# State space layer: the scan over tokens replaced by token-major tiles of 128 with decays split over seven levels of token pairs

## What was changed

The phase now works on 32 tiles of 128 tokens with the tokens on the partitions and the 256 inner channels along the row. There is no scan. A pair of tokens inside a tile is assigned to one of seven levels by the highest bit in which their numbers differ; at each level the decay between them is a factor of the earlier token times a factor of the later one. For each tile TensorE forms the logarithms of nine factors (seven levels, to the end, from the start) as fp32r products with constant 0/1 matrices, a high and a low part each; ScalarE takes their exponentials; VectorE masks the B-C products of the tile for all levels, multiplies the input by the factors (drives), multiplies the level results by the factors (weigh), sums nine terms with one reduction, and carries the state; TensorE multiplies masks and drives, two levels to a PSUM bank. TensorE works one tile ahead with the factors. The preparation of the next two chunks of 512 tokens and the end of the last one lie between these units; GpSimd has only a few operations a chunk. The biases are folded into matmuls, silu is made of Tanh. The expert weights are now loaded at the start of `moe_a`, one expert after the other.

```diff
             if make:
+                for e in range(N_FFN):
+                    for i, weight in enumerate(("ffn_w1", "ffn_w2")):
+                        sp.dma_start(raw[i][:, e * FF:(e + 1) * FF], w[weight][:, e * FF:(e + 1) * FF]).then_inc(loaded[e], 16)
                 sp.dma_start(small[:], w["ffn_small"]).then_inc(s["smalls"], 16)
...
                     act.wait_ge(filed[(e - 1) % NBUF], 16 * ((e - 1) // NBUF))
+                act.wait_ge(loaded[e], 32)
                 t = slice(e * FF, (e + 1) * FF)
...
             if make:
-                act.wait_ge(loaded, 32)
                 split_w(0)
...
+LEVELS = 7
+TO_END, FROM_START = LEVELS, LEVELS + 1
+FACTORS = LEVELS + 2
+NTILE = TOK // P
+TILES = SEQ // P
+PER = CH // P
+
...
+def tree_constants():
+    t = np.arange(P)
+    reach = np.zeros((FACTORS, P, P), np.float32)
+    for r in range(P):
+        p = (t // SCAN_CHUNK == r // SCAN_CHUNK) & (t <= r)
+        for k in range(LEVELS):
+            low = (t >> k) & 1 == 0
+            mid = ((t >> (k + 1)) << (k + 1)) + (1 << k)
+            inside = np.where(low, (r > t) & (r < mid), (r >= (t >> k) << k) & (r <= t))
+            reach[k] += p[:, None] * inside[None, :]
+        reach[TO_END] += p[:, None] * (r > t)[None, :]
+        reach[FROM_START] += p[:, None] * (r <= t)[None, :]
+    whole = reach[FROM_START][:, P - 1:]
+    s, t2 = t[:, None], t[None, :]
+    pairs = np.stack([((s >> (k + 1)) == (t2 >> (k + 1))) & ((s >> k) & 1 == 0) & ((t2 >> k) & 1 == 1) for k in range(LEVELS)]).astype(np.float32)
+    return {"m_reach": np.concatenate([reach.transpose(1, 0, 2).reshape(P, FACTORS * P), np.repeat(whole, 2, axis=1)], axis=1),
+            "m_pairs": pairs.transpose(1, 0, 2).reshape(P, LEVELS * P)}
 
 
...
-                    dve.wait_ge(s["drive"], k + 1)
-                    for h in range(NH):
-                        start = carry[:, h, n:n + 1] if g else 0.0
-                        dve.tensor_tensor_scan(state[n % 2][:, h, :], decay[g][:, h, :], drive[n % 2][:, h, :], start, ALU.mult, ALU.add).then_inc(s["state"], 1)
-                    if n == 0 and not first:
-                        take_sum(c - 1, 1 - g)
-                    dve.wait_ge(s["c_bank"], k + 1)
-                    after(dve, s["summed"], k - 1)
-                    dve.wait_ge(s["state"], (k + 1) * NH)
-                    dve.tensor_tensor(part[n % 2][:], state[n % 2][:], bank_c[:].unsqueeze(1).to_broadcast([P, NH, CH]), ALU.mult).then_inc(s["part"], 1)
...
+            def project(c, q):
+                if q == 0:
+                    pe.wait_ge(s["xn"], c + 1)
+                    if c == 0:
+                        pe.wait_ge(s["weights"], 1)
+                        pe.wait_ge(s["bias_r"], 1)
+                        pe.wait_ge(s["ones2"], 1)
+                else:
+                    pe.wait_ge(s["silu"], c * PER + q)
+                src = xn[c // 2 % 2]
+                t0 = c % 2 * CH + q * P
+                pe.matmul(bank_x[:, 0:INNER], ones2[:], bias_r[:], start=True, stop=False)
+                for j in range(CONV):
+                    pe.matmul(bank_x[:, 0:INNER], src[:, t0 + j:t0 + j + P], w_conv[:, j, :], start=False, stop=j == CONV - 1)
+                pe.matmul(bank_x[:, INNER:], src[:, t0 + CONV - 1:t0 + CONV - 1 + P], w_z[:], start=True, stop=True).then_inc(s["xz"], 1)
...
+            def exponents(i, unit):
+                c, q = tile_of(i)
+                n = i * UNITS + unit
+                if unit == 0 and q == 0:
+                    pe.wait_ge(s["dta_hi"], c + 1)
+                    pe.wait_ge(s["dta_lo"], c + 1)
+                    if c == 0:
+                        pe.wait_ge(s["reach"], 1)
+                after(pe, s["factor"], n - 1)
+                hi, lo = dta_hi[c % 2][:, q, :], dta_lo[c % 2][:, q, :]
+                for k in range(2 * unit, min(2 * unit + 2, FACTORS)):
+                    out = bank_s[n % 2][:, (k - 2 * unit) * INNER:(k - 2 * unit + 1) * INNER]
+                    pe.matmul(out, reach[:, k * P:(k + 1) * P], hi, start=True, stop=False)
+                    m = pe.matmul(out, reach[:, k * P:(k + 1) * P], lo, start=False, stop=True)
+                if unit == UNITS - 1:
+                    for h in range(2):
+                        out = bank_s[n % 2][:, INNER + 2 * h:INNER + 2 * h + 2]
+                        pe.matmul(out, hi[:, h * P:(h + 1) * P], reach[:, FACTORS * P:], start=True, stop=False)
+                        m = pe.matmul(out, lo[:, h * P:(h + 1) * P], reach[:, FACTORS * P:], start=False, stop=True)
+                m.then_inc(s["s"], 1)
...
+            def answers(i, unit):
+                c, q = tile_of(i)
+                n = i * Y_UNITS + unit
+                if unit == 0:
+                    pe.wait_ge(s["gram"], i + 1)
+                    pe.wait_ge(s["u"], c + 1)
+                after(pe, s["prod"], n - 1)
+                pe.wait_ge(s["drive"], i * W_OPS + unit + 1)
+                for at in range(2):
+                    k = 2 * unit + at
+                    out = bank_y[n % 2][:, at * INNER:(at + 1) * INNER]
+                    if k < LEVELS:
+                        rhs = u[c % 2][:, q, :] if k == 0 else drive[i % 2][:, k - 1, :]
+                        m = pe.matmul(out, gram[i % 2][:, k, :], rhs, start=True, stop=True)
+                    else:
+                        if not first(i):
+                            pe.wait_ge(s["stateT"], states(i))
+                        rhs = no_state if first(i) else stateT[i % 2]
+                        m = pe.matmul(out, c_rows[c % 2][:, q * P:(q + 1) * P], rhs[:], start=True, stop=True)
+                m.then_inc(s["y"], 1)
...
+            def gains(i):
+                c, q = tile_of(i)
+                if final(i):
+                    return
+                pe.wait_ge(s["drive"], (i + 1) * W_OPS)
+                pe.wait_ge(s["gram"], i + 2)
+                pe.wait_ge(s["bc_copied"], c + 1)
+                for h in range(2):
+                    m = pe.matmul(bank_m[:, P + h * N_STATE:P + (h + 1) * N_STATE], drive[i % 2][:, LEVELS - 1, h * P:(h + 1) * P],
+                                  bc[c % 2][:, q, 0:N_STATE], start=True, stop=True)
+                m.then_inc(s["ds"], 1)
...
+            def turn_state(i):
+                if first(i):
+                    return
+                pe.wait_ge(s["state"], states(i))
+                for h in range(2):
+                    m = pe.transpose(bank_m[0:N_STATE, INNER + h * P:INNER + (h + 1) * P], state[i % 2][:, h, :], K["ident"][:])
+                m.then_inc(s["turned"], 1)
...
+            for i in range(-2 * PER, NTILE + PER):
+                c, q = tile_of(i)
+                ahead, now = 0 <= i + 1 < NTILE, 0 <= i < NTILE
+                if ahead:
+                    products(i + 1)
+                for unit in range(Y_UNITS):
+                    if ahead:
+                        exponents(i + 1, unit)
+                    if now:
+                        answers(i, unit)
+                    if unit == 1 and now and ahead:
+                        gains(i)
+                    if unit < 3:
+                        extra(c, q, unit)
+                if ahead:
+                    exponents(i + 1, UNITS - 1)
+                    if now:
+                        turn_state(i + 1)
+                extra(c, q, 3)
...
+            def tanh(c, q):
+                n = c * PER + q
+                act.wait_ge(s["xz"], n + 1)
+                after(act, s["silu"], n - 1)
+                act.activation(th[q % 2][:].rearrange("p a c -> p (a c)"), bank_x[:], ACT.Tanh).then_inc(s["tanh"], 1)
...
+            def factors(i, unit):
+                n = i * UNITS + unit
+                act.wait_ge(s["s"], n + 1)
+                if unit == 0:
+                    after(act, s["drive"], (i - 1) * W_OPS)
+                    after(act, s["prod"], (i - 1) * Y_UNITS)
+                width = 2 * INNER if unit < UNITS - 1 else INNER + 4
+                at = 2 * unit * INNER
+                act.activation(factor[i % 2][:, at:at + width], bank_s[n % 2][:, 0:width], ACT.Exp).then_inc(s["factor"], 1)
...
+            def copy_state(i):
+                if first(i):
+                    return
+                act.wait_ge(s["turned"], states(i))
+                after(act, s["y"], (i - 1) * Y_UNITS)
+                act.activation(stateT[i % 2][:], bank_m[0:N_STATE, INNER:], ACT.Copy).then_inc(s["stateT"], 1)
...
+            def silu(c, q):
+                n = c * PER + q
+                dve.wait_ge(s["tanh"], n + 1)
+                if q == 0:
+                    after(dve, s["xcT"], 2 * c)
+                    after(dve, s["skipped"], c)
+                    after(dve, s["u"], c)
+                step = 1 + c % 3
+                dve.scalar_tensor_tensor(xz[:, 0:step + 1:step, q, :], th[q % 2][:], 1.0, bank_x[:].rearrange("p (a c) -> p a c", a=2),
+                                         ALU.add, ALU.mult).then_inc(s["silu"], 1)
```

(161 more changed lines are left out.)

701 lines of the change are left out of this document (347 added, 354 removed).

## The program it belongs to

```python
xc = silu(conv_b + sum_j conv_w[:, j] * xp[:, j:j + L, :])
proj = xc @ W_xproj                    # dt_raw, Bm, Cm
dt = softplus(dt_raw @ W_dt + b_dt)
A = -exp(A_log)
dt_cum = dth.reshape(b, nc, 64, N_HEADS, HEAD_DIM).cumsum(axis=2)
decay = exp(A * dt_cum).reshape(b, L, N_HEADS, HEAD_DIM)
def step(state, inp):
    x_t, dt_t, dec_t, B_t, C_t = inp
    state = state * dec_t[..., None] + (dt_t * x_t)[..., None] * B_t[:, None, None, :]
    y_t = einsum('bhdn,bn->bhd', state, C_t)
    return (state, y_t)
_, ys = lax.scan(step, state0, xs)
y = (y + xh * D_skip) * silu(z)
y = layernorm(y) * ln_g + ln_b
return y @ W_out
```

## Baseline

| | before |
|---|---|
| time, median of three runs | 3441.07 us |
| time of the profiled execution | 3431.66 us |
| its span | 3430.0 us |
| TensorE busy / weight loads | 2747.6 us / 1477.1 us |
| VectorE busy | 2130.5 us |
| ScalarE busy | 1696.3 us |
| GpSimd busy | 951.6 us |
| mean granted TensorE clock | 0.872 |

### Profiler output for the unedited kernel

How to read it: one execution, slowest core, us unless ns; L and a number is a source line. 1 busy time by engine, 2 the same in 40 slices (tenths; PEclk the granted TensorE clock), 3 DMA queues, 4 the chain that set the end, 5 groups by cost and what they waited for, 6 DMA issues and landing times. The chain is left out here.

```text
span 3430.0 us, 43915 instructions
## 1 busy us (share of the span) xinstructions
PE 2747.6 (80%) x12282; PEld 1477.1 (43%) x12282; DVE 2130.5 (62%) x3251; ACT 1696.3 (49%) x2889; POOL 951.6 (28%) x1009
## 2 busy tenths in 40 slices
PE   5777777776697783999999947896739999977887
PEld 2333333334586252555555515685312222224445
DVE  4999999995674352766676645673832332236666
ACT  3232333324585210556555525682329999954335
POOL 2444444444454010111111105453210000003214
PEclk8888888887899585899999967898769999988897
DMA  9400000002474214121312121473111111120000
GB/s 346 152 0 0 0 0 0 0 0 75 158 242 163 83 53 138 19 61 34 62 26 66 24 64 39 159 248 103 57 63 35 46 43 41 41 58 18 8 6 25
DMA packets 88235, 236.53 MB, mean 69 GB/s; under 512 B 16609, under 2 KB 19698, under 8 KB 80322
## 3 DMA queue, kind: packets, MB, share of 16 engines
q1 hardware_dynamic: 78146, 214.69, 20.9%
q0 software_dynamic: 9984, 20.60, 1.8%
HBM read 133.03 MB, written 98.47 MB: 67 GB/s over the span
## 5 line engine op out<-in xcount | busy, mean ns | idle before, releaser
L1691 DVE TENSOR_REDUCE attnbs_halves<-attnbs_bank_a 128x1 f32<-128x512 f32 (+3 forms) x768 | 388.7, 553 | 173.7 <-PE attnbs_bank_a L1583 138.2
L2141 ACT ACTIVATE attnas_PT<-attnas_ST 128x1024 f32<-128x1024 f32 x512 | 471.4, 1135 | 40.7 <-PE attnas_ST L2088 40.7
L1677 ACT ACTIVATE attnbs_PT<-attnbs_bank_b 128x512 f32<-128x512 f32 (+3 forms) x768 | 338.7, 496 | 236.0 <-PE attnbs_bank_b L1593 233.0
L1199 POOL TENSOR_TENSOR mamba_drive<-mamba_u,mamba_b_wide 128x1024 f32<-128x1024 f32 x128 | 307.4, 2402 | 367.4 <-DVE mamba_state L1158 230.8
L1581 PE MATMUL attnbs_bank_a<-attnbs_KA,attnbs_QA 120*128 120x512 f32 (+3 forms) x768 | 274.7, 381 | 54.8 <-DMA attnbs_KA<-attnb_k 54.3
L1593 PE MATMUL attnbs_bank_b<-attnbs_QA,attnbs_KA 122*128 122x512 f32 (+3 forms) x768 | 290.1, 398 | 24.6 <-ACT attnbs_PT L1677 20.0
L1037 ACT ACTIVATE mamba_b_wide<-mamba_bank_b 128x512 f32<-128x512 f32 x131 | 78.1, 596 | 462.1 <-PE mamba_bank_b L912 454.5
L952 PE MATMUL mamba_bank_y<-mamba_part,const_ident 128*128 128x512 f32 x512 | 296.7, 710 | 0.0
L2099 PE MATMUL attnas_O<-attnas_PT,attnas_VA 128*32 128x512 f32 x2048 | 274.7, 609 | 8.8 <-DVE attnas_sums L2155 7.8
L1756 POOL TENSOR_SCALAR_AFFINE_SELECT attnbs_PT<-attnbs_PT 128x256 f32<-128x256 f32 x256 | 104.1, 407 | 552.8 <-ACT attnbs_PT L1677 548.6
L2088 PE MATMUL attnas_ST<-attnas_QA,attnas_KA 32*128 32x512 f32 x1024 | 213.8, 500 | 46.0 <-DMA attnas_KA<-attna_k 44.6
(11 more groups left out here) (517 smaller groups left out, 5736.7 us busy)
## 6 DMA issues: line engine op xcount, KB each, us to landing
moe_rows<-X SPq DMA_DIRECT2D x2, 16900.0 KB, 86.6
moe_a_wbuf<-moe_weights SPq DMA_DIRECT2D x23, 1026.5 KB, 7.6
moe_b_wbuf<-moe_weights SPq DMA_DIRECT2D x23, 1026.5 KB, 7.7
attnbs_QA<-attnb_rel SPq DMA_DIRECT2D x16, 768.0 KB
moe_weights<-moe_a_wbuf SPq DMA_DIRECT2D x8, 1024.0 KB, 5.6
attnas_QA<-attna_q SPq DMA_DIRECT2D x128, 64.0 KB
attnb_rel<-attnbr_rows SPq DMA_DIRECT2D x16, 384.0 KB, 3.0
attnbs_QA<-attnb_q SPq DMA_DIRECT2D x96, 64.0 KB
```

What stands on the lines that cost most here:

```text
L1199: pool.tensor_tensor(drive[n % 2][:], u[g][:], b_wide[n % 4][:].unsqueeze(1).to_broadcast([P, NH, CH]), ALU.mult).then_inc(s["drive"], 1)
L1677: act.activation(PT[q % RING][:, g, 0:width], bank_b[u % RING][:, 0:width], ACT.Exp).then_inc(s["exp"], 1)
L1691: dve.tensor_reduce(halves[:, g, nt, half:half + 1], bank_a[at % RING][:, 0:width], AX.X, ALU.max).then_inc(s["maxed"], 2)
L2141: act.activation(PT[u % RING][:, 2 * pr:2 * pr + 2, :], ST[bank_of[u, pr]][:], ACT.Exp).then_inc(s["exp"], 1)
```

## On the chip

| | before | after |
|---|---|---|
| time, median | 3438.31 us (4 runs, 3428.94 to 3446.52) | 3315.46 us (4 runs, 3310.20 to 3330.21) |
| span of the profiled execution | 3430.0 us | 3311.8 us |
| VectorE busy from the start to the first load of `moe_a` | 699.47 us of 788.2 | 474.67 us of 650.2 |
| TensorE busy in the same stretch | 580.17 us | 481.57 us |
| mean granted TensorE clock in it | 0.86 | 0.86 |

A forecast was written before the change was run, and what follows sets the result against it. VectorE's scans bound the state space phase; then TensorE would, at 17 us a tile, 545 us. The phase ends near 630 instead of 770 us, weights take back 5 us: 3441 - 135 = 3306 us, range 3220 to 3400 us.

The forecast's parts named there:

- The main cause: State space phase: VectorE, busy 191.78 of 200 us, is the limit; removing its scans ends the phase 140 us earlier.
- TensorE becomes the limit: State space tiles: TensorE needs about 14.5 us a tile, 465 us, against VectorE's 12 us, 380 us; both near the limit.
- the exponents of a tile: TensorE's products for the factors' exponents in each tile: 3.8 us a tile, counted by columns.
- The larger miss: VectorE's sum of nine terms (2,304 elements) in each tile: 2.5 us.
- The fourth tile: A chunk's projections fall on every fourth tile and wait there for ScalarE and VectorE in turn; 2.5 us added for waits and clock.
- The sum: Whole program: 3441 - 135 = 3306 us, with 17 us a tile, 545 us, in the state space phase.
- The 15 us for the end: End of the state space phase: the last chunk's end takes 15 us, so the phase ends near 630 us.
- the late start: Start of the state space phase: filling the pipeline over two chunks should let the first tile start near 70 us.
- The weights at the start of the next phase: Expert weights, now loaded after the state space phase, take back about 5 us.
- The other side: TensorE at half clock for long stretches, handovers adding up: tile 22 us or more, about 3465 us; slower 0.10.

## Looking back

### Why the prediction of 3306 us was right, and which of its steps were not

The prediction was 3306 us with a range of 3220 to 3400 us; 3315 us was measured. It said that VectorE bound the state space phase by its scans, that the new tiles take much less of VectorE, that TensorE would then be the limit and a tile of 128 tokens take about 17 us, and that the phase would end 140 us earlier and the next one start 5 us slower.

**The main cause, as forecast: less work for the engine that was the limit.** In the state space phase VectorE was busy 699.5 us of 788.2 before and 474.7 us of 650.2 after; the scans alone were 208.3 + 206.3 us. The phase became 138 us shorter, and the whole program 123 us. Less than the 225 us of saved work came out, because VectorE no longer runs through: in one chunk's four tiles it was busy 59.2 of 71.8 us, and most of the rest is lost in one of the four. That the time follows VectorE's work was also tried directly: with 1.3 us a tile less of it (four additions in place of the reduction) the program took 3283 us instead of 3315.

Part of what went was not work. A scan took 1.21 or 1.27 us in the median, but 1.65 to 1.67 us in the mean, and up to 3.38 us beside GpSimd's product that makes the drive of a later state (all scans of the kernel before, min/median/max in ns; then one collision in its timeline):

```profile
L1158 DVE TENSOR_TENSOR_SCAN mamba_state<-mamba_decay,mamba_drive x128: 1191/1210/3383, 59.9 to 671.2; 128x512 f32<-128x512 f32 x128
L1158 DVE TENSOR_TENSOR_SCAN mamba_state<-mamba_decay,mamba_carry,mamba_drive x128: 1251/1272/3380, 145.4 to 760.4; 128x512 f32<-128x512 f32 x128
...
331.94 2.37 POOL L1199 TENSOR_TENSOR mamba_drive<-mamba_u,mamba_b_wide 128x1024 f32<-128x1024 f32 x1 [4.39 <-DVE mamba_state L1158]
333.03 3.53 DVE L1158 TENSOR_TENSOR_SCAN mamba_state<-mamba_decay,mamba_carry,mamba_drive 128x512 f32<-128x512 f32 x2
```

By the difference of mean and median that is about 107 of the 415 us of scans, an estimate. The prediction priced the scans by their mean and so could not see that the change also ends these collisions: GpSimd was busy 96 us of 200 before and 19 after. Scans without GpSimd's product beside them were not tried.

**Which engine sets a tile: the step "TensorE becomes the limit" was wrong for most of the phase.** Three of the four tiles of a chunk are set mainly by VectorE: they took 17.8, 14.5 and 15.0 us with VectorE busy 15.6, 13.3 and 14.9. Taking half of the exponents' products from TensorE left the first and the third at 17.8 and 15.0 us, while replacing VectorE's 4.1 us reduction by four additions of 2.8 us shortened them to 16.6 and 13.9 us. The second fell to 13.2 us with the additions, where the clock stayed at 1.00; at a low clock TensorE sets it (busy 18.4 of 18.6 us at 0.68). Two sizes were behind the error. An fp32r product of 256 columns was put at 0.21 us, half of a row's 0.43 us for 512 columns; but such products overlap, and a group of four of them takes 0.58 us in the trace. So the exponents of a tile cost about 3.1 us and not 3.8, and TensorE was busy 417.3 / 31 = 13.5 us a tile, not 14.5. The larger miss was the reduction. It was put at 2.5 us and took 4.10 us, 1.78 ns an element. The 2.5 us came from 0.55 us for 512 elements (1.08 ns each), but that row is a mean over four widths; 512 elements alone took 0.68 us there, 1.34 ns each. The nine terms lie 1,024 bytes apart, where the other reduction reads a row without gaps. The Trainium skill, page "SBUF — State Buffer", section "Door 1: The DMA port swizzle", says that SBUF has lines of 16 bytes and that an access that crosses to a new line pays a penalty; the 1.78 against 1.34 ns agree in direction, but no run here changed the stride alone, and the other reduction reads PSUM and takes a maximum.

**The fourth tile was right.** The prediction said that the projections fall on every fourth tile and wait there for ScalarE and VectorE in turn. That tile took 24.5 us, VectorE stood idle for 9 us of it, and with one tap of the convolution instead of four it took 20.5 us, while the second and third tiles stayed at 14.5 and 15.0 us. VectorE's waits there (timeline of the changed kernel, idle time in brackets):

```profile
292.12 0.69 DVE L1296 SCALAR_TENSOR_TENSOR mamba_xz<-mamba_th,mamba_bank_x 128x512 f32<-128x512 f32 x1 [2.95 <-ACT mamba_th L1152]
...
296.47 0.69 DVE L1296 SCALAR_TENSOR_TENSOR mamba_xz<-mamba_th,mamba_bank_x 128x512 f32<-128x512 f32 x1 [2.07 <-ACT mamba_th L1152]
...
300.62 0.69 DVE L1296 SCALAR_TENSOR_TENSOR mamba_xz<-mamba_th,mamba_bank_x 128x512 f32<-128x512 f32 x1 [2.15 <-ACT mamba_th L1152]
```

It waits for Tanh, and Tanh waits for the projection (ScalarE stood idle 3.1 to 5.1 us ahead of each of the same three): one pass of eleven matmul instructions between every two units of the tile.

**The sum was right by parts that cancel.** From the first tile's gating (109.6 us) to the last one's (636.0 us) a tile took 526.4 / 31 = 17.0 us, as predicted, but with VectorE at 435.8 / 31 = 14.1 us a tile instead of 12, TensorE at 13.5 instead of 14.5, and a spread from 14.4 to 24.5 us over the full chunks. The first tile's weighing came at 97.6 us instead of 70. Between 20 and 100 us no engine was busy for more than 49 of the 80 us, so the filling of two chunks looks like one chain of operations that wait for each other; no run shortened it by more than 3 us. The 15 us for the end were right (14 us from the last gating). Against the late start, the phase before had ended at 788 us and not at 770, since 26 us of serial work followed the last scan, which ended at 762 us; the prediction read the scans and not the end behind them. So 20 us more after the change and 18 us more before it cancelled, and that the sum came within 10 us of the measured time is in part luck.

**The weights at the start of the next phase: the direction was right, the size was not.** They cost 9.4 us instead of 5, and not by their own arrival: the 22 KB of biases were queued behind 18 weight loads, and ScalarE, whose program waits for them ahead of the rows, stood idle for 10.8 us. With the biases loaded first the rows came 7.9 us after the phase's first load, as before the change.

**The other side did not come about.** The prediction's way to a slower kernel was a tile of 22 us or more, by TensorE's half clock for long stretches. The mean granted clock of the phase is 0.86 before and after, and the tile took 17.0 us. But the clock is a cost that is larger than several of the changes tried. The second tile of a chunk takes 14.4 to 14.5 us in the changed kernel at clocks of 0.84 to 1.00, where VectorE sets it, and 17.4 us in one late chunk at 0.65. It took 18.6 us at 0.68 even with less work for VectorE, and 19.4 us at 0.50 even with less work for TensorE. The Trainium skill, page "TensorE: Matmul & The Clock Gate", section "HAM oscillation — how this bites in real kernels", gives idle gaps of TensorE as the cause of such swings. The trace agrees in part: in a chunk of the changed kernel the clock fell just behind a gap of 3.5 us. With that gap removed the tile was still at 0.60 in some chunks (17.8 us), and with the gap filled by products that nobody reads it was at 0.66 (16.3 us); gaps of 0.9 to 1.0 us were left there. Nor do the gaps tell how long the clock stays low: 3.2 us in a chunk of the changed kernel, 13.5 us with the four additions and 23.7 us with half of the exponents' products left out, with TensorE busy all the while. What decides the clock of that tile remains open.

### What to carry to other kernels

Read how far apart matmuls start, not how long one is shown, before calling TensorE the limit; and price a reduction by its own access pattern, from a row that holds one width only. Compare the median of a group with its mean: a gap between them can be time in which one engine waits for another and is still shown as busy. After a big change ask of each stage by itself what ends last: here four neighbouring tiles have two different limits, and a saving on one engine was worth 1.2 us in one tile and less than nothing in the next. When a bulk load moves, look what small load is queued behind it.

### What the runs showed of the hardware that was not expected

A VectorE operation on 4 elements a partition took 2.31 us, as long as the GpSimd product that had begun just before it, where the same operation takes 0.16 us alone:

```profile
315.14 2.35 POOL L1474 TENSOR_TENSOR mamba_skipped<-mamba_xz,mamba_skip 128x1024 f32<-128x1024 f32 x1
315.21 2.31 DVE L1402 SCALAR_TENSOR_TENSOR mamba_yshift<-mamba_ymoment,mamba_yrsd 128x4 f32<-128x4 f32 x1
...
638.58 0.16 DVE L1402 SCALAR_TENSOR_TENSOR mamba_yshift<-mamba_ymoment,mamba_yrsd 128x4 f32<-128x4 f32 x1 [1.12 <-POOL mamba_yrsd L1469]
```

The same happens once more in a chunk, when a 0.68 us product of VectorE takes 2.25 us beside GpSimd's making of the input. In the kernel before it happened to the scans, for about 107 us in all, as told above. The Trainium skill, page "SBUF — State Buffer", section "Who interferes with whom", says that a VectorE operation with two inputs in SBUF takes its second one through an interface that GpSimd shares, and blocks; the trace agrees, with about 2.1 + 1.6 = 3.7 us a chunk shown as busy time of VectorE.

Taking work from TensorE did not shorten this phase: with half of the exponents' products left out the clock between 100 and 600 us was 0.76 instead of 0.86, and the phase ended 28 us later.
